# Attention values issued for two heads behind each group of scores

## The edit

The values of a step are issued in two halves of two heads. The first half (heads 0 and 1) stands behind the first of the step's two groups of scores and waits for the first exponential of its tile alone; the second half (heads 2 and 3) stands behind the second group and the sums. Number and shape of the matmuls stay the same.

```diff
--- before.py
+++ after.py
@@ -1144,19 +1144,20 @@
                                            start=False, stop=True, skip_group_check=True)
                     mm.then_inc(qk_done, 1)
 
-                def values(i):
+                def values(i, half):
                     w, chunk, kt, cut, _, _, first, last = steps[i]
                     seg = units[w][0]
-                    if first and chunks[chunk][1] == 0:
+                    if half == 0 and first and chunks[chunk][1] == 0:
                         pe.wait_ge(seg.v_loaded, 16 * uses[w] + 16)
-                    pe.wait_ge(exp_done, 2 * i + 2)
-                    if first and chunk:
+                    pe.wait_ge(exp_done, 2 * i + half + 1)
+                    if half == 0 and first and chunk:
                         pe.wait_ge(o_copied, chunk)
-                    for h in range(HPG):
+                    for h in range(2 * half, 2 * half + 2):
                         part = slice(h * D, (h + 1) * D)
                         mm = pe.matmul(po[part, cut:CH], seg.v[:, kt, part], exps(i)[:, h, cut:CH], start=first, stop=last,
                                        skip_group_check=True)
-                    mm.then_inc(pv_done, 1)
+                    if half == 1:
+                        mm.then_inc(pv_done, 1)
 
                 def sum_of_tile(t, cols):
                     chunk = steps[t][1]
@@ -1193,13 +1194,14 @@
                 for u in range(LEAD):
                     scores(u)
                 for i in range(S):
-                    for u in (2 * i + LEAD, 2 * i + LEAD + 1):
-                        if u < U:
-                            scores(u)
-                    at(i)
-                    for t, cols in sums_at.get(i, []):
-                        sum_of_tile(t, cols)
-                    values(i)
+                    for half in range(2):
+                        if 2 * i + LEAD + half < U:
+                            scores(2 * i + LEAD + half)
+                        if half:
+                            at(i)
+                            for t, cols in sums_at.get(i, []):
+                                sum_of_tile(t, cols)
+                        values(i, half)
                 over.denominators = rest
 
             @block.scalar
```

## What the kernel has to compute

```python
def _L1_xattn_ref(q, k, v, Wq, bq, Wk, bk, Wv, bv, Wo, bo):
    ...
    scale = 1.0 / np.sqrt(D_K)
    scores = jnp.einsum('bhqd,bhkd->bhqk', qh, kh) * scale
    attn = jax.nn.softmax(scores, axis=-1)
    out = jnp.einsum('bhqk,bhkd->bhqd', attn, vh)
    concat = out.transpose(0, 2, 1, 3).reshape(B, LQ, D_MODEL)
    return concat @ Wo + bo
```

## Baseline

| | |
|---|---|
| time, median of 3 | 2141.49 us |
| the profiled execution, its own time | 2142.09 us |
| its span in the trace | 2140.4 us |
| TensorE (PE) busy | 2034.6 us, 95% |
| VectorE (DVE) busy | 1556.0 us, 73% |
| ScalarE (ACT) busy | 1392.7 us, 65% |
| granted TensorE clock, mean | 0.983 |
| scores of the context, all (L1139) | 566.8 us busy |
| values of the context, all (L1157) | 532.5 us busy |
| exponentials (L1225) | 1094.9 us busy |

### Its profile

The page is one execution under the profiler, slowest core; times in us unless marked ns, Lnnn a source line. Parts: engine busy times, 40 slices in busy tenths (PEclk is TensorE's granted clock), DMA queues, the critical chain, the costliest instruction groups (busy, mean ns, idle before and its releaser), DMA issues. The chain is left out here.

```text
span 2140.4 us, 49681 instructions
## 1 busy us (share of the span) xinstructions
PE 2034.6 (95%) x21372; PEld 862.2 (40%) x21372; DVE 1556.0 (73%) x1901; ACT 1392.7 (65%) x1660; POOL 361.2 (17%) x354
## 2 busy tenths in 40 slices
PE   8998999799999999999989999999799999999996
PEld 3444444343443433334444545454333333333332
DVE  5566564599898898989975333332289998999977
ACT  3233222799999899899842313131199999999935
POOL 3342332000000000001212121211012420000004
PEclk9999999899999999999999999999899999999998
DMA  6675364627566584577543101030178877777732
GB/s 201 211 271 193 123 172 150 145 42 169 124 135 134 124 169 111 106 163 190 109 114 106 59 21 60 21 85 21 51 169 179 174 168 163 160 164 171 176 128 79
DMA packets 171418, 284.09 MB, mean 133 GB/s; under 512 B 19177, under 2 KB 122033, under 8 KB 159026
## 3 DMA queue, kind: packets, MB, share of 16 engines
q1 hardware_dynamic: 158082, 188.50, 31.1%
q0 software_dynamic: 13104, 92.28, 21.6%
HBM read 117.94 MB, written 71.50 MB: 89 GB/s over the span
## 5 line engine op out<-in xcount | busy, mean ns | idle before, releaser
L1225 ACT ACTIVATE att_pt<-att_sc 128x1024 f32<-128x1024 f32 (+1 forms) x1216 | 1094.9, 1052 | 49.3 <-PE att_sc L1139 18.5
L1272 DVE TENSOR_TENSOR att_acc<-att_acc,att_pt 128x1024 f32<-128x1024 f32 (+2 forms) x752 | 838.8, 1175 | 96.0 <-ACT att_pt L1225 75.1
L1139 PE MATMUL att_sc<-const_shared_q,const_shared_k 97*32 97x512 f16 x4096 | 286.2, 386 | 18.9 <-issue 9.1
L1139 PE MATMUL att_sc<-keys_ctx_q,keys_ctx_k 97*32 97x512 f16 x4096 | 280.6, 380 | 7.3 <-ACT att_pt L1225 7.0
L1157 PE MATMUL att_po<-att_pt,const_shared_v 128*32 128x512 f32 x2048 | 267.6, 593 | 1.4 <-issue 1.4
L1157 PE MATMUL att_po<-att_pt,keys_ctx_v 128*32 128x512 f32 x2048 | 264.9, 593 | 0.0
L1239 POOL DMA_DIRECT2D att_pt<-att_pt x87 | 75.6, 869 | 1024.3 <-PE att_po L1157 1024.3
L1139 PEld LDWEIGHTS att_sc<-const_shared_q,const_shared_k 97*32 97x32 f16 x4096 | 101.8, 96 | 254.5 <-issue 130.1
L1139 PEld LDWEIGHTS att_sc<-keys_ctx_q,keys_ctx_k 97*32 97x32 f16 x4096 | 98.6, 95 | 243.1 <-issue 119.4
L1272 DVE TENSOR_TENSOR att_acc<-att_pt 128x1024 f32<-128x1024 f32 (+1 forms) x96 | 108.9, 1174 | 23.7 <-ACT att_pt L1225 21.0
L1834 DVE TENSOR_TENSOR ffn_htl<-ffn_h,ffn_hth 128x512 f16<-128x512 f32 x64 | 47.7, 748 | 95.4 <-POOL ffn_hth L1753 95.4
(11 more groups left out here) (293 smaller groups left out, 2873.6 us busy)
## 6 DMA issues: line engine op xcount, KB each, us to landing
att_pt<-att_pt POOLq DMA_DIRECT2D x87, 1024.0 KB, 8.2
VC<-ctx_v SPq DMA_DIRECT2D x16, 1024.0 KB, 4.4
KH<-ctx_kh SPq DMA_DIRECT2D x16, 512.0 KB, 3.0
KL<-ctx_kl SPq DMA_DIRECT2D x16, 512.0 KB, 4.1
const_shared_v<-VC SPq DMA_DIRECT2D x8, 1024.0 KB, 8.5
keys_ctx_v<-VC SPq DMA_DIRECT2D x8, 1024.0 KB, 8.9
const_xa<-in_x_dram SPq DMA_DIRECT2D x7, 1024.0 KB, 7.3
const_shared_k<-KH SPq DMA_DIRECT2D x16, 384.0 KB, 11.0
```

What stands on the lines that cost most here:

```text
L1139: mm = pe.matmul(sc[keys, 2 * (u % SLOTS) + h, cut:CH], seg.k[0:SK, kt // TT, head, kt % TT * P + band * D:kt % TT * P + (band + 1) * D], ...
L1225: act.activation(exps(i)[:, 2 * pair:2 * pair + 2, cut:CH], sc[:, 2 * (u % SLOTS):2 * (u % SLOTS) + 2, cut:CH], ACT.Exp, scale=EXP_SCALE). ...
L1272: dve.tensor_tensor(a[:, heads, cut:CH], other[:, heads, cut:CH], p[:, heads, cut:CH], ALU.add).then_inc(add_done, 1)
```

## Measured

The kernel now needs 0.66% more time.

With the change the kernel takes 2157.94 us (median of 6 runs, 2153.41 to 2160.28) beside 2143.33 us before (6 runs). The ratio is 1.0066, with a 95% interval of 1.0053 to 1.0079: slower by 14.6 us, where about 450 us were forecast. A ratio is estimated over all runs of both kernels and isn't exactly the quotient of the two medians. The profiled span is 2155.9 us against 2140.4, the granted clock 0.984 against 0.983.

What follows compares the result with a forecast made beforehand. TensorE and ScalarE were taken as nearly level in attention, with in-order TensorE setting the longer step after the change. About 400 us for context and 55 us for causal steps gave 2141 + 450 = 2590 us, range 2120 to 2630.

Steps and rivals of the forecast that it cites:

- the likeliest case: All attention steps: matmuls start in order, adding about 450 us for 2590 us in all; chance somewhat under half.
- the way by which every step was to become longer: Attention steps: scores wait in order behind each pair of heads' values, so a step takes 2.7 us against 1.90.
- the overlap of values and scores on TensorE: Attention steps on TensorE: scores can't start beside a pair's values, so a step costs 2 x 0.86 + 0.87 = 2.59 us.
- the term of 400 us: Context attention: 512 steps, each about 0.78 us longer, about 400 us.
- The other side: Attention: strips have own queues, a step falls towards 1.87 us, 2125 us in all; faster by over 0.3% had chance 0.22.
- The case between: Attention: strips may run ahead only a little, ending at 2150 to 2250 us; no chance of its own given.
- The term for the causal steps: Causal attention: 96 shorter steps, worth about 70 full ones, lose about 55 us.

## Looking back

### Why the prediction missed the size

**What was forecast.** 2590 us as the likeliest case, in a range of 2120 to 2630; measured were 2157.94 us against 2143.33 before. The direction was right and the size wrong by a factor of 30. The direction is partly luck: the way by which every step was to become longer didn't occur.

**The step that failed** is the overlap of values and scores on TensorE. The values of two heads fill only two of the four strips of 32 columns of its array. The prediction took the matmuls to start in order: "those scores wait until the pair is done, though two strips stand empty". From it came 2.59 us for a step, where it had been 1.73 us (2.7 against 1.90 us with the sums), and 0.78 us of loss for each of the 512 context steps, 400 us. The runs show the reverse. With two heads' values on two strips from 1020.23 us on, scores start on the other two at 1020.28, and the period of a step is 1.72 us. With only the context steps split the kernel took 2142.19 us, ratio 1.0000 (0.9988 to 1.0012), so the term of 400 us measures 0, within 3 us. The Trainium skill, "TensorE: Matmul & The Clock Gate", in the section "The mechanism" of Part 3, says that matmuls start and end strictly in program order. This trace disagrees for the starts: on two strips the first half of the values starts at 1020.23, before the last record of the score group that stands ahead of it in the program has started on the other two (1020.50).

**The other side**, the strongest rival, was that the strips have queues of their own. That is nearer to the mechanism, but it missed what followed. ScalarE was to gain from even delivery of scores, a step falling from 1.90 us towards the 1.87 us of two exponentials, which gave 2125 us. No row gave these 1.87 us: by its row of 0.96 us for one exponential, two take 1.93 us, more than the step it started from. The context chunks keep their 29.93 and 31.31 us because ScalarE had scores ready all along: in the middle of such a chunk its idle time before an exponential is 0.00 to 0.12 us in both traces. At 29.93 us for 16 steps such a chunk ran at 1.87 us a step before the change already. Even delivery has nothing to give to an engine that doesn't wait for scores.

**The case between** ("if the strips may run ahead only a little", 2150 to 2250 us) is where the time fell, and a limited run-ahead is what the trace shows in the causal steps. But it named no stage and no price for itself, and the loss isn't in every step. It is in the causal steps alone: with only these 96 split the kernel took 2158.01 us, ratio 1.0066 (1.0044 to 1.0088).

**The term for the causal steps** was 55 us and measures about 15. It too assumed that two strips stand empty for 0.86 us beside each pair.

**The main cause of the measured outcome** is the halving of the values in the 96 causal steps. With these steps whole and the context split, the loss of 14.6 us was gone (2142.19 us); with these alone split, it was all there (2158.01 us). In them the scores are cut to 128 to 512 columns and the exponentials are short, ScalarE runs out of scores, and TensorE's delay becomes time. Two things delay it. The larger one is the unequal work of the strips: with the four heads kept together, but all of them ahead of the second group of scores, the loss fell from 1.0066 (1.0044 to 1.0088) to 1.0019 (1.0009 to 1.0030), so by about 10 us (3 to 17 by the ends of the intervals). The trace shows its form. Beside a half of 0.86 us the free strips finish scores and masks of 128 columns, stop for about 0.3 us until the busy ones start their next record, and the group is complete only when the busy strips have done their part too: ScalarE waits 0.59, 0.46 and 0.59 us in a row where it waited 0.23. The smaller one is the place: values, and at a chunk's start the wait for the copied output, stand ahead of a group of scores that was free to go. With the heads together 0.19% is left; the kernel before with nothing but that wait moved ahead of the group, in the context chunks too, loses 0.18% (1.0008 to 1.0027). The two shares aren't separated exactly, as the kernel with the heads together has four heads ahead of the group and the change has two, and it also tells of finished values earlier.

**Why context steps don't pay.** A half keeps two strips for 0.86 us, and the two groups of scores that the other two take meanwhile are four records of 512 columns, 0.21 us apart, 0.86 us as well. The work fits, and ScalarE has a backlog over it. That the fit matters is a reading of the trace; no run changed the width of the scores.

**What stays open.** How many records a strip may run ahead wasn't measured. The pauses of up to 2.3 us in the second causal chunks have no cause in the profile; their number differs between profiles (seven such chunks sum to 120.5 us before, and to 114.9 us with the context alone split, though these steps have the same order in both). The first exponential of all starts at 389.3 us before and 392.2 us after, ahead of anything that the change touches. So single microseconds of the chunks don't add up to the total.

### What to carry to other kernels

Matmuls on different column strips of the array passed one another here, so a short stretch that filled only some strips was free where the work of the others fitted beside it and the consumer had a backlog; check both, stage by stage, before pricing it. A new order that is neutral in the long, uniform stages can cost in the short ones, where tiles are cut and buffers run dry: price these by themselves. And before expecting a gain from smoother delivery, look whether the receiving engine waits there at all.

### What the runs showed of the hardware

- Matmuls on different column strips can start out of the order of the program. Values on two strips ran from 1020.23 while scores started on the other two at 1020.28, 1020.50, 1020.71 and 1020.93 us, and a step of 16 score and 8 value records took 1.72 us whether its values filled four strips or two at a time.
- The run-ahead has a limit. Beside values of 512 columns the free strips started two short records, started nothing for 0.38 us, from 719.61 to 719.99, and went on 0.04 us after the busy strips' next record. With the causal steps alone split the same place shows the same: 718.84, then 719.22, 0.04 us after 719.18. That the busy strips hold the free ones back is read from these times; no run tested it.
- The signal of a group waits for the late strips. The group of scores whose marked last record started at 1020.93 (and ended at 1021.31, by the profile's modelled ends) raised its semaphore at 1021.72, 0.03 us after the same group's last record on the two late strips had ended at 1021.69. In the 256 groups of four cross-attention units of the first block the signal came 0.01 to 0.04 us after the end of the marked record before the change; after it, in 118 of them it came 0.27 to 0.89 us after.
